# Latent attention: rows normalised a batch earlier, three steps of the interleaving a head later

## What was changed

It alters no instruction, only the places where some stand in the programs of three engines. VectorE normalises the rows of batch `b + 4` at head 10 of batch `b`, instead of at head 0 of the batch after it (the first prepared batch keeps its place). In batches that prepare another (`ahead`), TensorE's value projection goes from head 5 to 6 and ScalarE's copy of it from 6 to 7; both turns of the outputs and the turn back go a head later, and so do VectorE's divisions. The output projection goes from head 11 to 12 in all batches, with the addition to `x` and the statistics behind it.

```diff
 # TensorE
-                        if u == 5:
+                        if u == 6:
                             project_v(b + PREP)
...
                     if behind:
-                        if u == 7:
+                        if u == 7 + ahead:
                             if ahead:
                                 pe.wait_ge(S["kv"], KV0 + 2 * (b + PREP) + 2)
                             pe.wait_ge(S["on"], 4 * b - 2)
                             turn_outputs(b - 1, 1)
-                        if u == 9:
+                        if u == 9 + ahead:
                             turn_back(b - 1)
-                        if u == 11:
+                        if u == 12:
                             project_out(b - 1)
-                    if now and u == 14:
+                    if now and u == 14 + ahead:
                         if behind:
                             pe.wait_ge(S["x_done"], b)
 # ScalarE
-                        if u == 6:
+                        if u == 7:
                             copy_v(b + PREP)
 # VectorE
-                    if u == 0 and ahead:
-                        normalise_batch(b + PREP)
+                    if u == 0 and b + PREP == EARLY:
+                        normalise_batch(EARLY)
+                    if u == 0 and 1 <= b and EARLY <= b - 1 + PREP < B:
+                        normalised(b - 1, 0)
...
                     if behind:
-                        if u == 8:
+                        if u == 8 + ahead:
                             normalised(b - 1, 1)
-                        if u == 12:
+                        if u == 13:
...
                             add_output(b - 1)
-                        if u == 13:
+                        if u == 14:
                             token_stats(dve, S, b - 1)
-                    if now and u == 15:
+                    if now and u == 10 and EARLY < b + 1 + PREP < B:
+                        normalise_batch(b + 1 + PREP)
+                    if now and u == 15 and not ahead:
                         normalised(b, 0)
```

## The computation

```python
def _L1_attn_ref(x, Wq, bq, Wl, bl, Wk, bk, Wv, bv, Wo, bo):
    q = (x @ Wq + bq).reshape(B, S, H, Dh)
    latent = x @ Wl + bl
    k = (latent @ Wk + bk).reshape(B, S, H, Dh)
    v = (latent @ Wv + bv).reshape(B, S, H, Dh)
    scores = jnp.einsum('bihd,bjhd->bhij', q, k) * SCALE
    attn = jax.nn.softmax(scores, axis=-1)
    out = jnp.einsum('bhij,bjhd->bihd', attn, v).reshape(B, S, D)
    return out @ Wo + bo
...
x = x + 0.5 * _L0_ffn_ref(_layernorm(x), ...)
x = x + _L0_attn_ref(_layernorm(x), ...)
x = x + 0.5 * _L0_ffn_ref(_layernorm(x), ...)
x = x + 0.5 * _L1_ffn_ref(_layernorm(x), ...)
x = x + _L1_attn_ref(_layernorm(x), ...)
x = x + 0.5 * _L1_ffn_ref(_layernorm(x), ...)
```

## Where the time went without the edit

| what | before |
| --- | --- |
| median of 3 runs (lowest, highest) | 844.33 us (843.9, 848.0) |
| span of the profiled execution | 839.7 us |
| TensorE matmuls busy | 748.8 us (89%) |
| VectorE busy | 584.1 us (70%) |
| ScalarE busy | 400.8 us (48%) |
| share of TensorE in the chain that ended last | 77% |
| share of VectorE in that chain | 11% |
| mean granted TensorE clock | 0.968 |

### Profiler output for the unedited kernel

One profiled execution on the slowest core, in us unless ns is written; L12 is line 12 of the kernel. 1 busy time (PEld: TensorE's weight loads), 2 busy tenths in 40 slices (PEclk: granted clock), 3 DMA queues, 4 the chain that ended last, 5 costly groups with the idle time before them and its releaser, 6 DMA issues.

```text
span 839.7 us, 21926 instructions
## 1 busy us (share of the span) xinstructions
PE 748.8 (89%) x8578; PEld 522.5 (62%) x8578; DVE 584.1 (70%) x1648; ACT 400.8 (48%) x998; POOL 194.6 (23%) x392
## 2 busy tenths in 40 slices
PE   1759999995769999998999788999999999998997
PEld 1535555552646777776787355555566777777885
DVE  5847778776864777687566766768765777776663
ACT  2534454542524544543554266667744444443443
POOL 6103454332110100000237145551200010000000
PEclk9969999997889999999999799999999999999998
DMA  6000000000000000000005303233000000000000
GB/s 234 0 1 1 1 1 2 1 1 1 1 1 2 3 3 3 2 3 2 2 11 137 81 22 96 78 96 96 4 2 2 3 2 3 2 2 2 14 14 26
DMA packets 13764, 20.06 MB, mean 24 GB/s; under 512 B 1504, under 2 KB 12128, under 8 KB 12256
## 3 DMA queue, kind: packets, MB, share of 16 engines
q1 hardware_dynamic: 13520, 18.48, 7.5%
q10 hardware_dynamic: 144, 0.20, 0.1%
HBM read 14.35 MB, written 4.19 MB: 22 GB/s over the span
## 4 chain that ended last, share of the span: by engine, by line
PE 77%; DVE 11%; issue 5%; ACT 4%; POOL 1%; DMA 1%; DVEq 0%; SPq 0%; ACTq 0%; POOLq 0%
PE bank L1819 8%; PE bank L1899 7%; PE bank L1885 5%; PE bank L1862 4%; PE bank L1925 3%; PE bank L1826 3%; PE bank L1148 3%; PE bank L1191 3%; PE bank L623 3%; PE bank L1176 2%; PE bank L2105 2%; PE bank L2057 2%; PE bank L2044 2%; PE bank L635 2%; PE bank L2052 2%
## 5 line engine op out<-in xcount | busy, mean ns | idle before, releaser
L1560 DVE TENSOR_REDUCE arena<-bank 128x2 f32<-128x512 f32 x128 | 84.9, 688 | 31.7 <-PE bank L1148 30.2
L2480 DVE TENSOR_REDUCE arena<-bank 128x4 f32<-128x768 f32 x64 | 61.4, 959 | 58.1 <-PE bank L1862 50.1
L1332 ACT ACTIVATE arena<-bank 128x512 f32<-128x512 f32 x128 | 74.6, 593 | 39.8 <-PE bank L1176 39.3
L1819 PE MATMUL bank<-arena,w_sb 128*128 128x256 f32 x256 | 73.5, 412 | 0.7 <-ACT arena L2185 0.7
L2397 POOL TENSOR_TENSOR arena<-arena,c_sb 128x8 bf16<-128x8 f32 x32 | 8.8, 276 | 268.8 <-issue 231.1
L2228 ACT ACTIVATE arena<-bank 128x768 f32<-128x768 f32 x64 | 51.9, 811 | 25.4 <-PE bank L1891 25.4
L1819 PEld LDWEIGHTS bank<-arena,w_sb 128*128 128x128 f32 x256 | 44.6, 193 | 19.4 <-issue 14.3
L1885 PE MATMUL bank<-arena 64*64 64x192 f32 (+1 forms) x1024 | 54.9, 309 | 0.0
L1148 PE MATMUL bank<-arena 72*128 72x256 bf16 x256 | 51.6, 285 | 2.9 <-DVE arena L1560 2.8
L1885 PEld LDWEIGHTS bank<-arena 64*64 64x64 f32 x1024 | 35.1, 132 | 25.5 <-issue 22.2
L1176 PE MATMUL bank<-arena 128*128 128x256 bf16 x256 | 49.6, 276 | 0.2
(11 more groups left out here) (312 smaller groups left out, 1746.9 us busy)
## 6 DMA issues: line engine op xcount, KB each, us to landing
arena<-q_dram SPq DMA_DIRECT2D x24, 192.0 KB
arena<-k_dram SPq DMA_DIRECT2D x24, 192.0 KB
w_sb<-w_dram SPq DMA_DIRECT2D x2, 1538.5 KB, 10.3
q_dram<-arena SPq DMA_DIRECT2D x24, 64.0 KB, 2.8
k_dram<-arena SPq DMA_DIRECT2D x24, 64.0 KB, 2.0
x<-x_dram SPq DMA_DIRECT2D x4, 256.0 KB, 4.6
out_dram<-x SPq DMA_DIRECT2D x4, 256.0 KB, 2.3
arena<-arena SPq DMA_DIRECT2D x32, 4.0 KB
```

What stands on the lines that cost most here:

```text
L1332: act.activation(a_pT[:, u % (2 * GROUP), :, :].rearrange("p k t -> p (k t)"), bank[2 + u % 2][:, :], ACT.Exp).then_inc(S["p"], 1)
L1560: dve.tensor_reduce(a_mx[:, i % 2, :, u % GROUP], bank[s % 2][:, :].rearrange("p (h k) -> p h k", h=HALVES), AX_X, ALU.max, negate=True).t ...
L1819: ins = pe.matmul(to[:, j * T:(j + 1) * T], w_sb[:, at:at + P], S["light_memory"].zT[b % 2][:], start=True, stop=True)
L2480: dve.tensor_reduce(S["light_memory"].mx[:, s, :, :, i].rearrange("p h j -> p j h"), two_banks(0)[:, :, 0:SPAN].rearrange("p j (h k) -> p ...
```

## A guess before measuring

The prediction took TensorE to set the pace in the latent attention. 844.3 less 6.7 us of removed waits plus 1.4 us of new ones makes 839.0; half a microsecond in reserve gives 839.5 us, between 836.8 and 843.8.

## Measured

New time over old: 0.9951, so close to no change.

The changed kernel takes 840.34 us (median of 6 runs, 838.21 to 842.97) against 844.24 us for the kernel before (6 runs, 843.9 to 848.0). The ratio is 0.9951, with a 95% interval of 0.993 to 0.9972: 3.9 us, or 2.4 to 5.9 us by the interval.

The account below looks back on a forecast made before the run.

Parts of the forecast that it names:

- given back: New TensorE waits, 1.4 us: 0.2 us in each of four batches for the values' copy, 0.3 us in two for the residual add.
- kept in reserve: Half a microsecond added to the forecast time for waits that close up less than they should.
- The normalisation's wait: TensorE's turn of normalised rows waits for VectorE, 4.2 us in 6 waits; four go, saving 2.8 us.
- The value projection a head later: TensorE's wait for VectorE's copy of the queries, 2.9 us in 5, all goes behind one head of scores and values.
- The output projection a head later: TensorE's wait for ScalarE's copy, 1.2 us in 6, falls to about 0.2 us, saving 1.0 us.
- The other side: VectorE, with maxima and normalisation before the divisions, falls behind about 1.5 us in five batches: 849 us; slower given 0.07.

## Looking back

### Why the prediction came out right, and which of its terms did not

**The cause of the gain.** The change saves 3.9 us, and most of it comes because VectorE's normalisation of the next batch's rows no longer stands in front of TensorE's turn of those rows. With this move alone the kernel took 840.15 us, with the whole change 840.34 us, against 844.1 to 844.2 us before. A prepared batch (one beside which another is prepared, taken from one key projection to the next) fell from 17.87 to 17.26 us by the move alone and to 17.20 us by the whole change. The gain sits where the turn stands: from the turn of the row maxima at head 13 to the next key projection 5.74 us became 5.21, and 5.12 with the move alone. The traces show a smaller part, 0.9 us, behind the last prepared batch, and it comes from the steps moved a head later.

**Point by point.** The prediction was 839.5 us, within 836.8 to 843.8, from savings of 6.7 us less 1.9 us given back or kept in reserve.

- *The normalisation's wait, 4 x 0.7 = 2.8 us.* Right in kind and nearly in size. By the move alone a prepared batch shortens by 0.61 us, which is 2.4 us in four batches. It is not free of return: TensorE now waits 0.3 us in each of four batches for ScalarE's copy of the turned rows, which was not foreseen.
- *The value projection a head later, 2.9 us.* This step failed. TensorE's wait of 0.6 us for VectorE's copied queries did go, but TensorE then reached head 9 sooner and waited 0.85 us for the row maxima, which GpSimd splits into bf16 parts only after five steps of splitting the queries. With the value projection alone put back, the 0.6 us returned, the wait at head 9 went, and the batch stayed at 17.16 us. The prediction took a wait that was last at its own place for one that was last in the batch; right behind it stood GpSimd, started by the same copy of the queries.
- *The output projection a head later, 1.0 us over six batches.* The wait of 0.2 us for ScalarE went. In the prepared batches nothing of it arrived: the head-later steps all together, without the normalisation's move, left them at 17.85 us. Behind the last prepared batch it did arrive: the two batches there whose whole length the traces give became 0.34 us shorter each, and the way from the fifth key projection to the last output projection 0.9 us in all (62.18 to 61.30 us with the head-later steps alone, 61.32 with the whole change). So the size was about right, and the place was not.
- *Given back, 0.2 us in four batches for the copy of the values and 0.3 us in two for the residual add.* Neither is in the list of TensorE's waits after the change.
- *The other side, VectorE falling behind by 1.5 us a batch.* It did not; a batch got shorter, not longer. Its 849 us do not follow from its own terms either: five times 1.5 us on top of 844.3 makes 851.8 us.

So the mechanism of the normalisation was right, but the time came out so close partly by luck: the largest term, 2.9 of the 6.7 us, was worth next to nothing, and the 1.4 us of returns that were subtracted were not there. These errors lie on both sides, and they met.

**What holds the batch.** In the changed kernel GpSimd has, from the copied queries to the row maxima of head 13, ten splitting steps and two small splits of maxima, 540.38 to 548.69 us without a pause: 8.3 us. Moving the maxima ahead of the last step in the queries' split alone only carried TensorE's wait from head 9 to head 13 (0.71 us there, batch 17.25 us). Moving them in both splits removed both waits, and the batch fell to 16.57 us and the kernel to 836.17 us, a ratio of 0.9915 against 0.9951 for the change. In the prepared batches the waits that the head-later steps removed were real, and they were worth time only once GpSimd's order was changed too. Whether the head-later steps would still be needed with that order was not tried.

**What stays open.** Four batches with 0.67 us less and 0.9 us behind them make 3.5 us, and the medians differ by 3.9; the interval of 2.4 to 5.9 us holds both, and single runs of either kernel lie some us apart. For the same reason the times do not show the 0.9 us by which the whole change should be ahead of the normalisation's move alone (840.34 against 840.15 us); only the traces do. One part of that spread is TensorE's clock. From about 468 us on, at the seam between two blocks, the granted clock was for some stretches 0.50 (1.2 of 2.4 GHz); TensorE was busy there for 7.1 us (before) and 7.8 us (after) of the 10 us from 470 to 480 us. The clock came back at different times. In these stretches of the kernel before and of the changed one, the columns are the stretch, its length, the busy us of five engines, the clock, and the DMA's share and rate. Before:

```profile
484.00:486.00 2.00, 2.00 (x13) 1.66 (x12) 0.87 (x2) 0.88 (x3) 0.00 (x0) 0.79 0.00 0
486.00:488.00 2.00, 1.39 (x11) 0.84 (x9) 2.00 (x4) 1.91 (x4) 0.87 (x3) 1.00 0.01 2
```

After:

```profile
484.00:486.00 2.00, 2.00 (x8) 1.52 (x6) 0.69 (x1) 0.86 (x3) 0.00 (x0) 0.50 0.00 0
486.00:488.00 2.00, 2.00 (x10) 1.35 (x9) 1.02 (x2) 0.76 (x2) 0.34 (x2) 0.50 0.01 2
```

In these two executions the changed kernel shows no gain in its first prepared batch, which begins in this stretch: 502.61 - 484.65 = 17.96 us, against 501.67 - 484.32 = 17.35 us before. With the normalisation moved alone, where the clock was back at 1.00 from 486 to 488 us, it was 17.22 us. The end of the two executions differs the other way: behind the last output projection, where the change alters nothing, the changed kernel took 836.4 - 615.50 = 220.9 us and the kernel before 839.7 - 617.49 = 222.2 us; the last 3 us with much TensorE work ran at a clock of 1.00 in the one (830 to 833 us) and of 0.50 in the other (833 to 836 us). That is why the comparisons above rest on whole batches at full clock, and not on the times alone.

### What to carry to other kernels

A wait that the profile names is worth its length only up to the next releaser behind it (the instruction that lets the waiting engine go on): before counting it as a gain, read in the timeline what the waiting engine needs next, and how much slack that has. Here the row that showed it was in the trace before: TensorE's turn of the row maxima at head 9 started 0.11 us after GpSimd's maxima were done (545.00 to 545.11), with no wait yet and no slack either; with the change it started 0.11 us after them again, and by then TensorE had waited 0.85 us. When a move takes a wait off one place and the batch keeps its length, follow the queue of the engine that delivers last, and change the order within it. Read a moved step in every kind of batch that it stands in: the output projection brought nothing in the prepared batches and 0.34 us in each of two others.

### What the runs showed of the hardware that was not expected

VectorE's two normalisation instructions (128x128 f32 each) took 0.59 us at head 0, where GpSimd was idle or at two small steps, and 1.12 us at head 10 of the changed kernel, where GpSimd was in its split; with the row maxima moved ahead in both of GpSimd's splits they took 1.32 us. Before:

```profile
534.59 0.59 DVE L314 TENSOR_SCALAR arena<-x,mean_var,roots 128x128 f32<-128x128 f32 x2
```

After:

```profile
546.40 1.12 DVE L314 TENSOR_SCALAR arena<-x,mean_var,roots 128x128 f32<-128x128 f32 x2
```

The Trainium skill, on its page "SBUF — State Buffer", section "Who interferes with whom", says that VectorE and GpSimd share a pair of ports, and that an instruction of this kind can take a mode in which it and a GpSimd instruction shut each other out for a whole instruction. The trace agrees as far as it goes, 0.59 against 1.12 us; no run here took GpSimd's work away from beside the normalisation, so the cause is argued and not shown. In the changed kernel no wait of TensorE stands behind the longer time. With the maxima moved ahead in both splits one does: TensorE waited 0.18 us for the row maximum that VectorE takes right behind the normalisation, and the chain that ended last runs through both.
